# First tiles narrowed to their attended columns, one cast moved to GpSimd, and new stage orders in a transformer kernel on eight cores

## The chip, the cores and the metric

The kernel runs on the 8 cores of one Trainium2 chip. Each core computes 256 of the 2048 rows of the output; the cores exchange nothing. The metric is the device time of the slowest core in microseconds. A core has a matrix engine (TensorE, PE; its weight loads are listed as PEld), VectorE (DVE), ScalarE (ACT), GpSimd (POOL) and SyncE (SP), which issues DMAs. The engines run their own instruction lists in order and wait for one another by semaphores.

## The reference

```
x: (1, 2048, 128); xn = layernorm(x)
s = global attention of xn: 16 heads of 8, softmax over 2048 keys, then @ Wo + bo
y = xn
for i in range(6):                                  # DEPTH
    # shift_tokens: the upper 64 of 128 features come from the row before
    t = shift_tokens(y) @ Wqkv[i]                   # 128 -> 3 x 1024, 16 heads of 64
    q, k = l2norm, learned scale, rotary with x-pos scale
    a = local attention: windows of 32 rows, each sees its own and the window before
    y = a @ Wo[i] + y                               # 1024 -> 128
    z = layernorm(shift_tokens(y)) * g + b
    h, gate = (z @ W1[i] + b1[i]) in two halves of 341
    y = (h * gelu(gate)) @ W2[i] + b2[i] + y
out = x + s * silu(y)
```

All arrays are float32.

## The kernel before, in words

A row of layer i depends on its own window, the window before and one row more for the shift. So a core needs, beside its own 256 rows, 34 more rows before them for each layer that still follows. It works on a buffer of 512 rows, four tiles of 128, tiles 2 and 3 being its own. `ATTENDED[l]` is the first row whose attention output layer `l` must have: 85, 119, 153, 187, 221 and 255 for `l` = 0 to 5. Layers 0 and 1 go over tiles 0 to 3, layer 2 takes tile 0 for its keys and values alone and then tiles 1 to 3, layers 3 to 5 take tiles 1 to 3. `WORK` lists these 21 (layer, tile) pairs, `n` is a place in it. `at(n)` counts those with attention, `fed(n)` those that go through the net as well, `kv(n)` all. `windows(n)` (L860) leaves out windows of 32 rows ahead of `ATTENDED`, for the scores and for the product with the values; all that follows in a tile is done on all 128 rows. Activations lie transposed, features on partitions and rows as columns, in `XS` (layer input) and `YS` (after attention).

The program has stages: A (layer norm, projections of the global attention, to about 34 us), B (the global attention, to about 157 us), D (the six layers, to about 530 us) and E (the end). The change is in D, but for one memset in B.

In stage D one step of `n` is some 45 stages, spread over the engines:

- VectorE splits the tile's `XS` into a rounded high half and the rest (`split_x_high` L982, `split_x_low` L996: `x_hi`, `x_lo`). TensorE projects (`queries`, `keys`, `values`, L1262), each half `h` of the heads as three products: high by high, high by low, low by high. For that the weights are split too: `w_raw` into `w_hi` (VectorE, the cast of `split_share`, L973) and `w_lo` (GpSimd, the subtraction, L918), one third in each of the first three steps of a layer for the layer after it. SyncE reloads `w_raw` behind the subtraction (L906).
- ScalarE squares, VectorE sums (`sum_q`, `sum_k`) and multiplies with the rotary table (`rotate_q`, `rotate_k`, L1004), GpSimd adds the two products (`add_q`, `add_k`, L936) and multiplies with the reciprocal norms (`normalize_q`, `normalize_k`, L950), which ScalarE makes in three small instructions (`norms_q`, `norms_k`). GpSimd also makes the next tile's table (`table`, L926), once the rotations of the tile are done with the old one.
- TensorE turns q and k (`turn_queries`, `turn_keys`), ScalarE copies them (`save_qT`, `save_kT`), TensorE makes masked scores (mask L1313, scores L1318), VectorE `maxima` and `less_max`, ScalarE `exponentials`, TensorE turns them, ScalarE `save_pT`, TensorE `outputs` (L1337), which needs the values that SyncE has moved to windows (10 DMAs a tile, L892 to L895), VectorE `divide`, TensorE `turn_outputs`, ScalarE `save_oT`, TensorE `out_projection` (L1354), VectorE `residual_y` (L1075).
- The net: `centered`, `variance` on TensorE with `square_y`, `deviation` on ScalarE, `scale_y` and `gain_y` (L1098) on VectorE, `gates` and `ungated` (L1374), `gelu` with two table loads, `gated` (L1106), `down` (L1390), `residual_x` (L1111), which writes `XS` for the next layer. In tile 1 (`LAST_BEFORE`) both residuals have an extra instruction or two on one column, since the first column of tile 2 is scaled by `keepcol`.

Each engine's order is a list written out by hand, which `run` (L865) goes through once a round: an entry is a stage, the half of the heads, a lag and a counter, and in round `i` the stage is done for `n = i - lag`. So the stages of up to four tiles interleave, and the period of the rounds is the time of a step. In layers of three tiles the input of tile t in the next layer is three steps behind its input in this one.

## Time and profile before

| | |
|---|---|
| median of 3 runs | 537.7 us (537.36 to 537.82) |
| profiled execution | 538.24 us |
| its span on the slowest core (core 7) | 535.5 us |
| spans of the eight cores | 532.4 to 535.5 us, granted clock 0.973 to 0.983 |
| TensorE busy | 483.7 us, 90% of the span |
| VectorE busy | 451.5 us, 84% |
| ScalarE busy | 429.5 us, 80% |
| GpSimd busy | 271.2 us, 51% |

Busy time is that of the records; matmuls are pipelined, so records of TensorE overlap and start to start is the better measure. The same holds by some 0.04 to 0.1 us for the other engines. The time between the span and the execution's own time (2.7 us) lies around the first and the last instruction.

### The profile page before, as it was taken

What the parts mean: (1) busy time and instruction counts of PE and PEld (TensorE: products, weight loads), DVE (VectorE), ACT (ScalarE), POOL (GpSimd) and SP (SyncE); (2) the same over time, 40 slices, a digit from 0 to 9 for tenths busy, and PEclk for the clock granted to TensorE, in tenths of its full rate; (3) what the DMA queues carried; (4) which work ended last, traced back from release to release, by engine and by line L of the source; (5) the groups of instructions that cost most, each with busy time, mean ns of one, the idle gap of its engine ahead of it and who ended that gap; (6) DMA issues with size and microseconds to landing.
All of it is one profiled execution on the core that took longest, in us unless ns stands there. A gap on an engine that the chain in (4) does not pass through costs nothing. (4 is left out here: it accounts for less than half of the span.)

```text
span 535.5 us, 14157 instructions; the slowest of 8 cores (532.4 to 535.5 us)
## 1 busy us (share of the span) xinstructions
PE 483.7 (90%) x5058; PEld 354.8 (66%) x5058; DVE 451.5 (84%) x926; ACT 429.5 (80%) x885; POOL 271.2 (51%) x225
## 2 busy tenths in 40 slices
PE   0688999999789999999989789999999999999984
PEld 0454444545367877887768567777877887778763
DVE  5749799994799999999959799999999999989652
ACT  2852799997678989899868878899889888998753
POOL 5032003203668756756833788548756775656500
PEclk9998799999999999999989899999999999999995
DMA  5059701100044222322630143504324231422210
GB/s 147 1 104 251 268 5 41 52 30 2 1 119 119 62 71 71 89 80 71 180 103 1 39 121 102 172 11 119 96 75 155 80 80 40 127 80 70 56 36 10
DMA packets 24148, 44.65 MB, mean 83 GB/s; under 512 B 4752, under 2 KB 9120, under 8 KB 23696
## 3 DMA queue, kind: packets, MB, share of 16 engines
q1 hardware_dynamic: 22672, 41.89, 26.9%
q0 software_dynamic: 688, 1.41, 1.7%
q8 instruction: 41, 0.67, 0.5%
q10 hardware_dynamic: 720, 0.46, 0.4%
q14 instruction: 27, 0.22, 0.2%
HBM read 19.49 MB, written 0.13 MB: 37 GB/s over the span
## 5 line engine op out<-in xcount | busy, mean ns | idle before, releaser
L951 POOL TENSOR_TENSOR rotn<-rot,rnorm 128x512 f32<-128x512 f32 x82 | 85.5, 1044 | 58.1 <-ACT rnorm L1179 43.0
L523 DVE TENSOR_REDUCE part<-banks 128x2 f32<-128x1024 f32 x64 | 75.2, 1219 | 7.0 <-PE banks L684 6.8
L947 POOL TENSOR_TENSOR rot<-rot 128x512 f32<-128x512 f32 x40 | 51.2, 1280 | 54.5 <-DVE rot L1010 54.5
L629 ACT ACTIVATE prob<-ps_e 128x512 f32<-128x512 f32 x128 | 69.3, 598 | 6.7 <-PE ps_e L725 5.1
L1269 PE MATMUL banks<-w_hi,x_hi 128*128 128x512 f32 x120 | 58.0, 483 | 8.3 <-issue 6.2
L1010 DVE TENSOR_TENSOR rot<-banks,tab 128x256 f32<-128x256 f32 x156 | 57.9, 411 | 0.0
L1199 ACT ACTIVATE kT<-turns,halves 128x512 f32<-128x512 f32 x84 | 53.0, 687 | 5.6 <-PE turns L1258 4.9
L940 POOL TENSOR_TENSOR rot<-rot 128x512 f32<-128x512 f32 x38 | 54.9, 1444 | 1.1 <-DVE rot L1010 1.1
L1007 DVE TENSOR_TENSOR rot<-banks,tab 128x512 f32<-128x512 f32 x78 | 53.0, 679 | 0.3 <-issue 0.2
L1258 PE MATMUL turns<-ident,rotn 128*128 128x128 f32 x328 | 46.7, 275 | 5.1 <-POOL rotn L951 4.1
L1269 PE MATMUL banks<-w_hi,x_lo 128*128 128x512 f32 x120 | 47.9, 399 | 0.0
L1269 PE MATMUL banks<-w_lo,x_hi 128*128 128x512 f32 x120 | 47.7, 398 | 0.0
L1318 PE MATMUL banks<-kT,qT 128*32 128x128 f32 x1104 | 44.1, 281 | 0.0
L1258 PEld LDWEIGHTS turns<-ident,rotn 128*128 128x128 f32 x328 | 37.3, 141 | 9.4 <-POOL rotn L951 4.9
L1337 PE MATMUL turns<-big,pT 128*32 128x128 f32 x1104 | 42.5, 275 | 0.0
L1354 PE MATMUL ff<-oT,wo_sb 128*128 128x128 f32 x320 | 42.2, 275 | 0.2 <-ACT oT L1139 0.2
L725 PE MATMUL ps_e<-qs,ks 32*128 32x256 f32 x256 | 40.8, 346 | 0.8 <-ACT prob L629 0.7
L1354 PEld LDWEIGHTS ff<-oT,wo_sb 128*128 128x128 f32 x320 | 40.1, 191 | 2.0 <-ACT oT L1139 0.5
L740 PE MATMUL ps_o<-prob,vs 128*9 128x256 f32 x512 | 41.1, 396 | 0.3 <-ACT prob L629 0.3
L1318 PEld LDWEIGHTS banks<-kT,qT 128*32 128x32 f32 x1104 | 33.1, 112 | 11.4 <-issue 11.4
L725 PEld LDWEIGHTS ps_e<-qs,ks 32*128 32x128 f32 x256 | 27.1, 195 | 14.0 <-issue 7.6
L1269 PEld LDWEIGHTS banks<-w_hi,x_hi 128*128 128x128 f32 x120 | 22.8, 190 | 20.4 <-issue 11.4
(174 smaller groups left out, 1152.2 us busy)
## 6 DMA issues: line engine op xcount, KB each, us to landing
big<-big SPq DMA_DIRECT2D x120, 128.0 KB, 2.4
w_raw<-in_lqkv SPq DMA_DIRECT2D x18, 512.0 KB, 4.1
big<-big SPq DMA_DIRECT2D x80, 64.0 KB, 2.0
wo_sb<-in_lwo SPq DMA_DIRECT2D x6, 512.0 KB, 6.4
w_sb<-in_lw SPq DMA_DIRECT2D x6, 384.0 KB, 7.0
ks<-w_hi SPq DMA_DIRECT2D x8, 256.0 KB, 8.3
w_sb<-in_lw SPq DMA_DIRECT2D x6, 192.0 KB, 7.0
xin<-in_x_all SPq DMA_DIRECT2D x4, 256.0 KB, 8.5
```

The lines of the kernel that those rows point to most:

```text
L523: dve.tensor_reduce(part[:, n % 2, i // CHUNK, :, i % CHUNK:i % CHUNK + 1], ps_s[:, u % SRING], AX.X, ALU.max).then_inc(v_max, 1)
L629: act.activation(prob[:, u % PSLOTS], ps_e[:, ESLOT["exp", u] % ERING], ACT.Exp, scale=GD ** -0.5).then_inc(a_exp, 1)
L725: mm = pe.matmul(ps_e[:, r, k * OWN:(k + 1) * OWN], ks[rows, n // 2, tile * P:(tile + 1) * P], qs[rows, n // 2, :], start=True, stop=True)
L940: pool.tensor_tensor(rot[:, 0, HEADS[h]], rot[:, 0, HEADS[h]], rot2[:, 0, HEADS[h]], ALU.add).then_inc(g_addq[h], 1)
L951: pool.tensor_tensor(rotn[:, part, HEADS[h]], rot[:, part, HEADS[h]], rnorm[:, part, HEADS[h]].unsqueeze(2).broadcast_to([P, PAIRS, HD]), ...
L1007: dve.tensor_tensor(rot[:, part, HEADS[h]], x3, tab[:, 2 * part].unsqueeze(1).broadcast_to([P, PAIRS, HD]), ALU.mult)
L1010: last = dve.tensor_tensor(rot2[:, part, HEADS[h], a:a + hh], x3[:, :, b:b + hh], tab[:, 2 * part + 1, a:a + hh].unsqueeze(1).broadcast_to ...
L1199: last = act.activation(kT[:, PAIR[h], s, WIN:WIN + P], turns[:, h, :].rearrange("p (q t) -> p q t", t=P), ACT.Copy, scale=halves[:, s:s + 1])
L1258: last = pe.transpose(ps[:, h, p * P:(p + 1) * P], src[:, 2 * p:2 * p + 2, :].rearrange("p h d -> p (h d)"), ident[:])
L1269: last = pe.matmul(ps[:, h, :], a[:], b[:, l % 2, at_col:at_col + BANK], start=(k == 0), stop=(k == 2))
L1318: last = pe.matmul(ks[rows, h, p * P:(p + 1) * P], qT[:, h * (PAIRS // 2) + p, rows], kT[:, h * (PAIRS // 2) + p, :, c * WIN:c * WIN + KEY ...
L1354: last = pe.matmul(ff[:, 0:P], wo_sb[:, l % 2, q, :], oT[:, q, :], start=(q == 0), stop=(q == PAIRS - 1))
```

## The change

Three things are changed. First, a helper `live(n, j)` gives the columns of a tile from its first attended window on, and the output projection, both residuals, the layer norm and the net work on these alone: columns 64 to 127 in the first tile of layer 0, 96 to 127 in that of layer 1, 32 to 127 in layer 3, 64 to 127 in layer 4, and 96 to 127 in layer 5, which has no net. In all other tiles it is the whole tile. `YS` is set to zero whole in stage B. Second, the cast of a third of the weights to `w_hi` goes from VectorE to GpSimd, directly ahead of the subtraction, which waits for it. Third, the four lists of `run` are new.

```diff
-                dve.memset(first["YS"][DIM // 2:, 0:1], 0.0).then_inc(v_const, 1)
+                dve.memset(first["YS"][:], 0.0).then_inc(v_const, 1)
...
+        def live(n, j=0):
+
+            return slice(j * P + windows(n).start * WIN, (j + 1) * P)
+
...
                     cols = slice(share * INNER, (share + 1) * INNER)
+                    pool.wait_ge(w_in[share], 16 * (l + 1))
+                    if l >= 2:
+                        pool.wait_ge(p_v[1], kv(BEGIN[l - 1] - 1))
+                    pool.tensor_copy(w_hi[:, l % 2, cols], w_raw[:, cols]).then_inc(w_split_hi, 1)
                     pool.wait_ge(w_split_hi, SHARES * l + share + 1)
                     pool.tensor_tensor(w_lo[:, l % 2, cols], w_raw[:, cols], w_hi[:, l % 2, cols].bitcast(F32),
                                        ALU.subtract).then_inc(w_split_lo, 1)
...
-            run(((add_q, 0, 1, at), (add_k, 0, 1, kv), (normalize_q, 0, 1, at), (normalize_k, 0, 1, kv),
-                 (table, None, 0, kv), (add_k, 1, 1, kv), (normalize_k, 1, 1, kv), (add_q, 1, 0, at),
-                 (split_share, None, 1, kv), (normalize_q, 1, 0, at)))
+            run(((normalize_q, 0, 5, at), (normalize_q, 1, 5, at), (add_k, 0, 5, kv), (normalize_k, 0, 5, kv),
+                 (add_k, 1, 5, kv), (table, None, 4, kv), (normalize_k, 1, 5, kv), (split_share, None, 5, kv),
+                 (add_q, 0, 4, at), (add_q, 1, 4, at)))
...
-            def split_share(n):
-                if to_split(n):
-                    l, share = to_split(n)
-                    cols = slice(share * INNER, (share + 1) * INNER)
-                    dve.wait_ge(w_in[share], 16 * (l + 1))
-                    if l >= 2:
-                        dve.wait_ge(p_v[1], kv(BEGIN[l - 1] - 1))
-                    dve.tensor_copy(w_hi[:, l % 2, cols], w_raw[:, cols]).then_inc(w_split_hi, 1)
...
-                    dve.tensor_tensor(YS[HIGH, c + 1:c + P], ff[HIGH, 0:P - 1], XS[HIGH, c + 1:c + P], ALU.add)
+                    dve.tensor_tensor(YS[HIGH, c + a + 1:c + P], ff[HIGH, a:P - 1], XS[HIGH, c + a + 1:c + P], ALU.add)
                 else:
-                    dve.tensor_tensor(YS[HIGH, c + 1:c + P + 1], ff[HIGH, 0:P], XS[HIGH, c + 1:c + P + 1], ALU.add)
-                dve.tensor_tensor(YS[LOW, c:c + P], ff[LOW, 0:P], XS[LOW, c:c + P], ALU.add).then_inc(v_y, 1)
+                    dve.tensor_tensor(YS[HIGH, c + a + 1:c + P + 1], ff[HIGH, now], XS[HIGH, c + a + 1:c + P + 1], ALU.add)
+                dve.tensor_tensor(YS[LOW, c + a:c + P], ff[LOW, now], XS[LOW, c + a:c + P], ALU.add).then_inc(v_y, 1)
...
-                dve.tensor_tensor(yn0[:], norm[:, 0:P], rstd[:], ALU.mult).then_inc(v_yn0, 1)
+                dve.tensor_tensor(yn0[:, live(n)], norm[:, live(n)], rstd[:, live(n)], ALU.mult).then_inc(v_yn0, 1)
...
-                dve.tensor_scalar(yn[:], yn0[:], gcol[:, l:l + 1], bcol[:, l:l + 1], ALU.mult, ALU.add).then_inc(v_yn, 1)
+                dve.tensor_scalar(yn[:, live(n)], yn0[:, live(n)], gcol[:, l:l + 1], bcol[:, l:l + 1], ALU.mult, ALU.add).then_inc(v_yn, 1)
...
                 for j in range(FFT):
-                    last = dve.scalar_tensor_tensor(out=hidden[:, j, :], in0=ff[:, j * P:(j + 1) * P],
-                                                    scalar=b1col[:, 0, j, l:l + 1], in1=gate[:, j, :], op0=ALU.add,
+                    last = dve.scalar_tensor_tensor(out=hidden[:, j, live(n)], in0=ff[:, live(n, j)],
+                                                    scalar=b1col[:, 0, j, l:l + 1], in1=gate[:, j, live(n)], op0=ALU.add,
                                                     op1=ALU.mult)
                 last.then_inc(v_hid, 1)
...
-                width = P - 1 if t == LAST_BEFORE else P
+                now = live(n)
+                a = now.start
+                stop = P - 1 if t == LAST_BEFORE else P
...
-                dve.scalar_tensor_tensor(out=XS[HIGH, c + 1:c + 1 + width], in0=ff[HIGH, 0:width], scalar=bias[HIGH],
-                                         in1=YS[HIGH, c + 1:c + 1 + width], op0=ALU.add, op1=ALU.add)
-                last = dve.scalar_tensor_tensor(out=XS[LOW, c:c + P], in0=ff[LOW, 0:P], scalar=bias[LOW],
-                                                in1=YS[LOW, c:c + P], op0=ALU.add, op1=ALU.add)
+                dve.scalar_tensor_tensor(out=XS[HIGH, c + a + 1:c + 1 + stop], in0=ff[HIGH, a:stop], scalar=bias[HIGH],
+                                         in1=YS[HIGH, c + a + 1:c + 1 + stop], op0=ALU.add, op1=ALU.add)
+                last = dve.scalar_tensor_tensor(out=XS[LOW, c + a:c + P], in0=ff[LOW, now], scalar=bias[LOW],
+                                                in1=YS[LOW, c + a:c + P], op0=ALU.add, op1=ALU.add)
...
-            run(((divide, 0, 3, at), (sum_k, 0, 2, kv), (gated, None, 4, fed), (sum_k, 1, 2, kv), (divide, 1, 3, at),
-                 (residual_x, None, 4, fed), (split_x_high, None, 1, kv), (split_x_low, None, 1, kv),
-                 (rotate_k, 1, 2, kv), (sum_q, 1, 1, at), (rotate_q, 1, 1, at), (sum_q, 0, 1, at),
-                 (split_share, None, 2, kv), (residual_y, None, 3, at), (rotate_q, 0, 1, at), (maxima, 0, 2, at),
-                 (less_max, 0, 2, at), (maxima, 1, 2, at), (less_max, 1, 2, at), (scale_y, None, 3, fed),
-                 (denominators, 0, 2, at), (denominators, 1, 2, at), (gain_y, None, 3, fed), (rotate_k, 0, 1, kv)))
+            run(((sum_q, 0, 1, at), (rotate_q, 0, 1, at), (residual_y, None, 3, at), (rotate_q, 1, 1, at),
+                 (maxima, 0, 2, at), (less_max, 0, 2, at), (maxima, 1, 2, at), (less_max, 1, 2, at),
+                 (scale_y, None, 3, fed), (denominators, 0, 2, at), (gain_y, None, 3, fed), (sum_k, 0, 1, kv),
+                 (denominators, 1, 2, at), (rotate_k, 0, 1, kv), (divide, 0, 2, at), (gated, None, 3, fed),
+                 (sum_k, 1, 1, kv), (divide, 1, 2, at), (residual_x, None, 3, fed), (split_x_high, None, 0, kv),
+                 (split_x_low, None, 0, kv), (rotate_k, 1, 1, kv), (sum_q, 1, 0, at)))
         @block.scalar
...
-                act.activation(ysq[:], norm[:, 0:P], ACT.Square).then_inc(a_ysq, 1)
+                act.activation(ysq[:, live(n)], norm[:, live(n)], ACT.Square).then_inc(a_ysq, 1)
-                act.activation(logvar[:], norm[:, P:2 * P], ACT.Ln, bias=eps[:, 0:1]).then_inc(a_lnv, 1)
+                act.activation(logvar[:, live(n)], norm[:, live(n, 1)], ACT.Ln, bias=eps[:, 0:1]).then_inc(a_lnv, 1)
-                act.activation(rstd[:], logvar[:], ACT.Exp, scale=-0.5).then_inc(a_rstd, 1)
+                act.activation(rstd[:, live(n)], logvar[:, live(n)], ACT.Exp, scale=-0.5).then_inc(a_rstd, 1)
...
-                    last = act.activation(gate[:, j, :], norm[:, j * P:(j + 1) * P], ACT.Gelu,
+                    last = act.activation(gate[:, j, live(n)], norm[:, live(n, j)], ACT.Gelu,
-            run(((square_y, None, 4, fed), (norms_q, None, 2, at), (exponentials, 0, 3, at),
-                 (deviation, None, 4, fed), (square_k, 0, 2, kv), (exponentials, 1, 3, at), (save_pT, 0, 3, at),
-                 (square_k, 1, 2, kv), (save_pT, 1, 3, at), (gelu, None, 4, fed), (carry_keys, 0, 2, kv),
-                 (carry_keys, 1, 2, kv), (save_v, 1, 2, kv), (norms_k, None, 2, kv), (save_oT, 0, 3, at),
-                 (save_v, 0, 2, kv), (square_q, 1, 1, at), (save_oT, 1, 3, at), (save_qT, 0, 2, at),
-                 (square_q, 0, 1, at), (save_qT, 1, 2, at), (save_kT, 0, 2, kv), (save_kT, 1, 2, kv)))
+            run(((save_pT, 0, 2, at), (square_k, 1, 1, kv), (save_pT, 1, 2, at), (gelu, None, 3, fed),
+                 (carry_keys, 1, 1, kv), (save_v, 1, 1, kv), (save_oT, 0, 2, at), (norms_k, None, 1, kv),
+                 (save_v, 0, 1, kv), (save_qT, 0, 1, at), (square_q, 1, 0, at), (save_oT, 1, 2, at),
+                 (square_q, 0, 0, at), (save_qT, 1, 1, at), (save_kT, 0, 1, kv), (save_kT, 1, 1, kv),
+                 (carry_keys, 0, 0, kv), (norms_q, None, 0, at), (square_y, None, 2, fed), (exponentials, 0, 1, at),
+                 (deviation, None, 2, fed), (square_k, 0, 0, kv), (exponentials, 1, 1, at)))
...
-                    last = pe.matmul(ff[:, 0:P], wo_sb[:, l % 2, q, :], oT[:, q, :], start=(q == 0), stop=(q == PAIRS - 1))
+                    last = pe.matmul(ff[:, live(n)], wo_sb[:, l % 2, q, :], oT[:, q, live(n)], start=(q == 0), stop=(q == PAIRS - 1))
...
-                pe.matmul(norm[:, 0:P], center[:], YS[:, t * P:(t + 1) * P], start=True, stop=True).then_inc(p_mu, 1)
+                pe.matmul(norm[:, live(n)], center[:], YS[:, live(n, t)], start=True, stop=True).then_inc(p_mu, 1)
-                pe.matmul(norm[:, P:2 * P], mean_w[:], ysq[:], start=True, stop=True).then_inc(p_var, 1)
+                pe.matmul(norm[:, live(n, 1)], mean_w[:], ysq[:, live(n)], start=True, stop=True).then_inc(p_var, 1)
-                    last = pe.matmul(ps[:, j * P:(j + 1) * P], w1_sb[:, l % 2, a, j * P:(j + 1) * P], yn[:], start=True,
+                    last = pe.matmul(ps[:, live(n, j)], w1_sb[:, l % 2, a, j * P:(j + 1) * P], yn[:, live(n)], start=True,
...
-                    last = pe.matmul(ff[:, 0:P], w2_sb[:, l % 2, j, :], hidden[:, j, :], start=(j == 0),
+                    last = pe.matmul(ff[:, live(n)], w2_sb[:, l % 2, j, :], hidden[:, j, live(n)], start=(j == 0),
-            run(((queries, 1, 1, at), (turn_queries, 0, 2, at), (queries, 0, 1, at), (out_projection, 0, 3, at),
-                 (turn_queries, 1, 2, at), (turn_keys, 0, 2, kv), (out_projection, 1, 3, at), (turn_keys, 1, 2, kv),
-                 (scores, 0, 2, at), (centered, None, 3, fed), (scores, 1, 2, at), (variance, None, 3, fed),
-                 (keys, 0, 1, kv), (turn_probabilities, 0, 2, at), (keys, 1, 1, kv), (turn_probabilities, 1, 2, at),
-                 (outputs, 0, 2, at), (gates, None, 3, fed), (ungated, None, 3, fed), (outputs, 1, 2, at),
-                 (values, 1, 1, kv), (down, None, 3, fed), (values, 0, 1, kv), (turn_outputs, 0, 2, at),
-                 (turn_outputs, 1, 2, at)))
+            run(((keys, 0, 2, kv), (turn_probabilities, 0, 3, at), (keys, 1, 2, kv), (turn_probabilities, 1, 3, at),
+                 (gates, None, 4, fed), (ungated, None, 4, fed), (outputs, 0, 3, at), (outputs, 1, 3, at),
+                 (values, 1, 2, kv), (turn_outputs, 0, 3, at), (down, None, 4, fed), (values, 0, 2, kv),
+                 (turn_outputs, 1, 3, at), (turn_queries, 0, 2, at), (queries, 1, 1, at), (queries, 0, 1, at),
+                 (out_projection, 0, 3, at), (turn_queries, 1, 2, at), (turn_keys, 0, 2, kv),
+                 (out_projection, 1, 3, at), (turn_keys, 1, 2, kv), (scores, 0, 2, at), (centered, None, 3, fed),
+                 (scores, 1, 2, at), (variance, None, 3, fed)))
```

The rest of the diff is of the same kind.

## Rows read from the trace of the kernel before

**Rows 1.** Timeline of VectorE, `x_hi`: start us, length us, engine, line, operation.

```profile
358.81 0.23 DVE L994 CAST x_hi<-XS 128x128 fp32r<-128x128 f32 x1
...
376.65 0.23 DVE L994 CAST x_hi<-XS 128x128 fp32r<-128x128 f32 x1
...
394.94 0.23 DVE L994 CAST x_hi<-XS 128x128 fp32r<-128x128 f32 x1
```

**Rows 2.** Timeline of TensorE's products, one step.

```profile
359.47 0.47 PE L1269 MATMUL banks<-w_hi,x_hi 128*128 128x512 f32 x1
...
361.38 1.05 PE L1354 MATMUL ff<-oT,wo_sb 128*128 128x128 f32 x8
362.27 1.04 PE L1258 MATMUL turns<-ident,rotn 128*128 128x128 f32 x8
...
370.10 0.65 PE L1258 MATMUL banks<-ident,probD 128*128 128x128 f32 x4
370.69 1.07 PE L1337 MATMUL turns<-big,pT 128*32 128x128 f32 x24
371.69 0.94 PE L1374 MATMUL norm<-yn,w_sb 128*128 128x128 f32 x6
...
375.03 0.83 PE L1390 MATMUL ff<-hidden,w_sb 128*128 128x128 f32 x6
```

**Rows 3.** Timeline of VectorE.

```profile
299.37 1.16 DVE L1098 TENSOR_SCALAR yn<-yn,gcol,bcol 128x128 f32<-128x128 f32 x1
...
340.33 1.17 DVE L1001 TENSOR_TENSOR x_lo<-XS,x_hi 128x128 fp32r<-128x128 f32 x1
...
359.07 0.29 DVE L1001 TENSOR_TENSOR x_lo<-XS,x_hi 128x128 fp32r<-128x128 f32 x1
...
363.53 0.97 DVE L980 CAST w_hi<-w_raw 128x1024 fp32r<-128x1024 f32 x1
...
370.19 0.63 DVE L1063 TENSOR_REDUCE den<-probD 128x8 f32<-128x512 f32 x1
...
370.98 0.34 DVE L1098 TENSOR_SCALAR yn<-yn,gcol,bcol 128x128 f32<-128x128 f32 x1
```

**Rows 4.** Timeline of GpSimd.

```profile
299.41 1.04 POOL L951 TENSOR_TENSOR rotn<-rot,rnorm 128x512 f32<-128x512 f32 x1
...
340.31 1.04 POOL L951 TENSOR_TENSOR rotn<-rot,rnorm 128x512 f32<-128x512 f32 x1 [2.38 <-ACT rnorm L1179]
...
359.42 1.05 POOL L951 TENSOR_TENSOR rotn<-rot,rnorm 128x512 f32<-128x512 f32 x1 [2.32 <-ACT rnorm L1179]
360.80 0.74 POOL L934 TENSOR_TENSOR tab<-rope_sb,scales 128x256 f32<-128x256 f32 x1 [0.33 <-DVE rot L1010]
361.50 1.28 POOL L947 TENSOR_TENSOR rot<-rot 128x512 f32<-128x512 f32 x1
362.91 1.04 POOL L951 TENSOR_TENSOR rotn<-rot,rnorm 128x512 f32<-128x512 f32 x1
363.91 1.72 POOL L940 TENSOR_TENSOR rot<-rot 128x512 f32<-128x512 f32 x1
365.59 2.36 POOL L923 TENSOR_TENSOR w_lo<-w_raw,w_hi 128x1024 fp32r<-128x1024 f32 x1
...
377.27 1.04 POOL L951 TENSOR_TENSOR rotn<-rot,rnorm 128x512 f32<-128x512 f32 x1 [2.33 <-ACT rnorm L1179]
```

**Rows 5.** Groups by line: line, operation, shapes, count, busy us, mean ns.

```profile
L1106 DVE SCALAR_TENSOR_TENSOR hidden<-ff,b1col,gate 128x128 f32<-128x128 f32 x57 | 16.5, 345 | 6.3 <-PE ff L1374 3.0 <-issue 1.6 <-ACT gate L1240 1.2
...
L508 POOL MEMSET big<- 128x1024 f32 x1 | 1.0, 951 | 18.5 <-DVE mcols L534 18.5
```

**Rows 6.** Timeline of TensorE's weight loads.

```profile
337.28 0.19 PEld L1269 LDWEIGHTS banks<-w_hi,x_hi 128*128 128x128 f32 x1 [0.20 <-issue]
337.39 0.19 PEld L1269 LDWEIGHTS banks<-w_lo,x_hi 128*128 128x128 f32 x1
```

**Rows 7.** Timeline of ScalarE, the first of the norms of k.

```profile
376.30 0.30 ACT L1173 ACTIVATE clamped<-ssum,tiny 128x16 f32<-128x16 f32 x1
```

More of the change, by code:

```diff
@@ L1114, in residual_x @@
                 bias = b2col[:, l:l + 1]
-                width = P - 1 if t == LAST_BEFORE else P
+                now = live(n)
+                a = now.start
+                stop = P - 1 if t == LAST_BEFORE else P
                 dve.wait_ge(p_w2, fed(n))
```

## The prediction

> **What bounds the kernel now.** I read the table of busy shares first: TensorE 90%, VectorE 84%, ScalarE 80%, GpSimd 51%, so no engine stands out. Then the timelines of each engine over one stretch of the layer stage, because the 20 steps of that stage repeat one pattern, and the shares over a span don't say which wait ends last. The length of a step is read from one `x_hi` to the next: 17.84 us (358.81 to 376.65), and 18.29 us (376.65 to 394.94) where the residual of the tile before the core's own columns adds two one-column instructions [rows 1]. In the regular step TensorE has hardly a gap: queries at 359.47, output projection at 361.38, outputs at 370.69, gates at 371.69, down at 375.03 [rows 2]. It waits for others only a few tenths at a time, as ahead of outputs 0, which start 0.59 us after the four transposes at 370.10, though four instructions take 0.44 us at the rate of eight in 0.89 (361.38 to 362.27) [rows 2]. So TensorE carries the period, and the path that closes the loop is down, `residual_x`, `x_hi`, `x_lo`, queries: `x_lo` ends at 359.36 and queries start at 359.47 [rows 2, 3]. VectorE is next: it has the cast in most steps, and still reaches `x_lo` in time.
>
> The third view is VectorE against GpSimd. The same 128x128 subtraction into `x_lo` takes 0.29 us at 359.07 and 1.17 us at 340.33, where GpSimd's 1.04 us `normalize_k` has started 0.02 us ahead of it; it ends 0.13 us behind that. The 0.34 us `gain_y` takes 1.16 us at 299.37, beside a GpSimd instruction that runs 299.41 to 300.45. The cast at 363.53 takes 0.97 us, though it may only begin as the GpSimd instruction of 362.91 ends at 363.95, and GpSimd's next add then shows 1.72 us instead of 1.28 [rows 3, 4]. These VectorE instructions and a GpSimd instruction exclude each other for a whole instruction. The Trainium skill (SBUF — State Buffer, "Who interferes with whom") states this as an exclusive lock on a shared port pair, for two-port modes and for two SBUF inputs. By that rule, the trace agrees, the waits go to whichever comes second.
>
> **The change part by part.** *Cast to GpSimd.* It takes 15 casts of 0.97 us from VectorE [rows 3]. VectorE isn't what a step waits for, so I give this zero on the path; if it were, it would be 15 x 0.97 = 14.6 us. On GpSimd the cast has no row. Below it lies a memset of the same 1024 columns, 0.95 us [rows 5]; above it the two-input subtraction of 1024 columns, 2.36 us [rows 4]. I take 1.07, near the memset, as one operand less is read, and 0.13 for the wait on its own semaphore that GpSimd shows between 361.50 + 1.28 and 362.91 [rows 4]. GpSimd is idle half of the time, so the length alone costs nothing; where the instructions lie does (below). The DMAs of `w_raw` and the moves of `v` keep their places behind the same semaphores, whose subtraction ends near where it did.
>
> *Narrow tiles.* Five first tiles are projected on 64, 32, 96, 64 and 32 of 128 columns, four of them go through the net. On TensorE the full instructions come to 0.89 us for eight (361.38 to 362.27), 0.11 each [rows 2]. If that went with the columns, 2.75 tiles of 16 and 2.0 tiles of 22 instructions of 0.11 us would save 4.8 + 4.8 = 9.6 us. But the stationary side keeps 128 columns, and two weight loads with no product between them to wait for start 0.11 us apart (337.28, 337.39) [rows 6]: the loads alone fill the 0.11. I take zero. The Trainium skill (TensorE: Matmul & The Clock Gate, "LDWEIGHTS") gives a load as its columns over 1.2 GHz, 107 ns for 128; by that rule narrowing the moving side saves nothing, and by the array's streaming alone it would save the 9.6. VectorE's and ScalarE's shares get shorter: a 128-column gating instruction is 345 ns [rows 5], of which I estimate some 1 ns a column (0.63 us for the 512 columns of 370.19 [rows 3]), so half a tile is 3 x 0.07 there and as much again in the residuals; behind TensorE this shows only in the loop's tail, 0.1 to 0.2 us in two tiles that are near it. I take 0.3 in all.
>
> *`YS` set to zero whole* is half a us on VectorE early in the previous stage, where it waits for the first keys: zero.
>
> *Orders.* Lags between stages are the same once the lists are turned against each other. What changes: on TensorE `turn_queries 0` goes ahead of queries 1, the gates and the other half of the net ahead of outputs 0, `turn_outputs 0` ahead of down. On VectorE `gain_y` goes ahead of denominators 1, `sum_k 0` forward, `rotate_q 0` ahead of `residual_y`. On ScalarE a carry of keys leaves the tail after the gelu and goes with `norms_q` ahead of `square_y`, and `save_oT 0` goes ahead of `norms_k`. On GpSimd the table goes behind `add_k 1`, and both halves of q behind the split. Gates fill the hole ahead of outputs 0: 0.59 - 0.44, less what the later ysq gives back, is -0.13 us a step. Against it, down now has `values 0`, `turn_outputs 1` and `turn_queries 0` between itself and queries 1; I find `x_lo` 0.04 us too late. A step is then 17.84 - 0.13 + 0.04 = 17.75 us, and 18 full steps give -1.6 us. `normalize_k 0` starts at 377.27, 0.97 us behind the norms at 376.30 [rows 4, 7], that is 17.80 us into the step; with one carry out of the norms' way and one copy in it I put it at 17.90. That is 0.25 us before queries 1 instead of 0.05 (359.42 against 359.47 [rows 2, 4]), so in the five steps with the extra columns a blocked `x_lo` comes free earlier against queries 1: -0.3 each with rounding, -1.5 us.
>
> Sum: -1.6 - 1.5 - 0.3 = -3.4 us. The profiled execution took 538.24 us (span 535.5 and 2.7 around it); 538.24 - 3.4 = 534.8. It lies 0.5 above the median of 537.7, so I say **534.3 us**.
>
> **Where it can turn.** After the change GpSimd has no pause from `add_k 1` to `normalize_q 1` in a step that splits weights. Take the start of `turn_queries 0` as 0. `x_lo` starts at +0.07 instead of -0.40, so what followed `rotate_k 1` at 360.80 (1.33) starts at 1.80. Then add 1.24, table 0.70, normalize 1.00, cast 1.20, subtraction 2.33, two adds 2.48: `normalize_q 0` starts at 10.75 [rows 4]. `gain_y` stood at 370.98, 11.51; without the 0.79 us of denominators 1 (370.19 to 370.98) and 0.05 later it comes at 10.77 [rows 3]. It is needed by gates, at about 11.12. These two meet within my error.
>
> **Rivals.** (1) *`gain_y` loses the port.* If `normalize_q 0` is first, `gain_y` ends at 10.75 + 1.04 + 0.13 = 11.92 and gates start 0.8 late; if it only meets the tail of an add, 0.3 late. With 0.54 on average in the 15 casting steps that is +8.1 us: 534.3 + 8.1 = 542.4. It decides from the point where GpSimd's instruction starts ahead of `gain_y` and ends over 0.2 behind its start. For it: no pause on GpSimd there, and the row at 299.37 [rows 3]. Against: 0.1 us of phase avoids most of it. A late TensorE would also bring `x_lo` under `normalize_k 0` in regular steps, 0.66 more in some: up to 548. (2) *Part of the steps meet*, as phases differ between layers: some 3 us lost, 537.5, no difference. (3) *The products shorten with the columns*, or VectorE was the bound after all: -9.6, or the part of 14.6 that TensorE's gaps allow, near 17.1 us a step at best: 524 to 529. Against: the two loads 0.11 us apart [rows 6], and TensorE's nearly unbroken starts [rows 2].
>
> **How the numbers follow.** Forecast 0.42; rival 1 0.34; rival 2 0.14; rival 3 0.10. The profile can't give the meeting of `gain_y` nearer than 0.2 us, hence both signs: the forecast's own range is 532.5 to 536. The range 529.5 to 544 leaves out the best of rival 3 and the worst of rival 1. A difference under 0.2% (1.1 us) can't be told from none; faster is the forecast and rival 3, less an edge, slower is rival 1 with a share of rival 2: 0.49, 0.14, 0.37.
>
> **What would show it.** Step from `x_hi` to `x_hi` of 17.7 to 17.8; `gain_y` at 0.34 us, not near 1, in casting steps; cast on GpSimd near 1.07; output projections of narrow tiles still 0.11 us an instruction; `x_lo` of 1.1 us only in the steps with extra columns. The prediction is wrong if `gain_y` is blocked in most steps, if the eight narrow products take clearly under 0.89, or if TensorE gets gaps over 0.5 us elsewhere.

## The result, and the profile after

Time after: 543.95 us, median of 4 runs (543.9 to 544.35). The kernel before, beside it on the same chip, took 537.76 us (4 runs, 537.36 to 540.21). The ratio is 1.0105, 95% interval 1.0068 to 1.0142: **slower by 1.1%**, some 6 us. The forecast was 534.3 us; rival 1, which ends slower, had 542.4. In some executions the cores of one die or of both are several per cent slower at a lower granted clock, and the medians and ratios here leave those executions out.

The page of the kernel after, span and busy shares. Nothing here tells why: TensorE's busy time is what it was (484.5 us for 483.7), and its share is a point lower because the span is longer.

```profile
span 542.4 us, 14157 instructions; the slowest of 8 cores (538.8 to 542.4 us)
...
PE 484.5 (89%) x5058; PEld 357.2 (66%) x5058; DVE 450.1 (83%) x911; ACT 431.3 (80%) x885; POOL 279.5 (52%) x240
```

The step from one `x_hi` to the next answers [rows 1]. The timeline of VectorE after, on the slowest core (start us, length us), first one of the early steps and then the step that stands where [rows 1] has its regular one:

```profile
189.85 0.20 DVE L1064 RECIPROCAL rdenD<-den 128x8 f32<-128x8 f32 x1
189.97 0.89 DVE L1099 TENSOR_SCALAR yn<-yn,gcol,bcol 128x128 f32<-128x128 f32 x1
...
361.83 0.23 DVE L993 CAST x_hi<-XS 128x128 fp32r<-128x128 f32 x1
362.09 0.29 DVE L1000 TENSOR_TENSOR x_lo<-XS,x_hi 128x128 fp32r<-128x128 f32 x1
...
372.64 0.20 DVE L1064 RECIPROCAL rdenD<-den 128x8 f32<-128x8 f32 x1
373.10 0.59 DVE L1099 TENSOR_SCALAR yn<-yn,gcol,bcol 128x128 f32<-128x128 f32 x1 [0.26 <-issue]
...
380.02 0.23 DVE L993 CAST x_hi<-XS 128x128 fp32r<-128x128 f32 x1
380.28 1.01 DVE L1000 TENSOR_TENSOR x_lo<-XS,x_hi 128x128 fp32r<-128x128 f32 x1
```

This regular step with a cast takes 18.19 us (361.83 to 380.02), not 17.84 and not my 17.75. `gain_y` takes 0.59 us here and 0.89 in the early step; of 19 it takes over 0.5 us 13 times, up to 1.08, where the kernel before had one [rows 3]. The `x_lo` at 380.28 is held up in a regular step, which the kernel before never had.

The timeline of GpSimd after, the same two steps; it answers [rows 4]:

```profile
189.73 2.05 POOL L959 TENSOR_TENSOR rotn<-rot,rnorm 128x512 f32<-128x512 f32 x2
...
363.72 1.28 POOL L955 TENSOR_TENSOR rot<-rot 128x512 f32<-128x512 f32 x1 [0.37 <-DVE rot L1009]
...
366.63 1.04 POOL L929 CAST w_hi<-w_raw 128x1024 fp32r<-128x1024 f32 x1
367.75 2.37 POOL L931 TENSOR_TENSOR w_lo<-w_raw,w_hi 128x1024 fp32r<-128x1024 f32 x1
370.07 2.54 POOL L948 TENSOR_TENSOR rot<-rot 128x512 f32<-128x512 f32 x2
372.56 2.05 POOL L959 TENSOR_TENSOR rotn<-rot,rnorm 128x512 f32<-128x512 f32 x2
...
380.11 1.04 POOL L959 TENSOR_TENSOR rotn<-rot,rnorm 128x512 f32<-128x512 f32 x1 [2.38 <-ACT rnorm L1182]
```

In the early step `normalize_q` 0 starts at 189.73 and `gain_y` at 189.97, 0.12 us behind the start of the reciprocal; it ends at 190.86, just behind `normalize_q` 0 (the first of the two instructions in that row, 189.73 + 1.05). In eleven of the 13 held-up cases the start of `normalize_q` 0 lies between 0.24 us ahead of `gain_y` and 0.01 us behind it. The later step is a mild case: `gain_y` starts only at 373.10, 0.46 us behind the reciprocal, and ends at 373.69, behind `normalize_q` 0 (372.56 + 1.05). The idle 0.26 us ahead of it is not GpSimd's doing, as the same pause stands there in e1 below; what makes it isn't shown. And the `normalize_k` 0 of 380.11 is 0.17 us ahead of `x_lo`.

Being a little ahead doesn't always save `gain_y`. Here it starts with `normalize_q` 0 or just ahead of it, while GpSimd's add before that still runs for 0.04 us, and it waits for the whole of `normalize_q` 0:

```profile
245.64 1.08 DVE L1099 TENSOR_SCALAR yn<-yn,gcol,bcol 128x32 f32<-128x32 f32 x1
...
244.40 1.28 POOL L948 TENSOR_TENSOR rot<-rot 128x512 f32<-128x512 f32 x1
245.64 2.04 POOL L959 TENSOR_TENSOR rotn<-rot,rnorm 128x512 f32<-128x512 f32 x2
```

TensorE after, and then the waits of its weight loads between 160 and 494 us (us in total, times, longest):

```profile
362.01 0.60 PE L1261 MATMUL turns<-ident,rotn 128*128 128x128 f32 x4
...
372.68 0.64 PE L1261 MATMUL banks<-ident,probD 128*128 128x128 f32 x4
373.75 0.94 PE L1377 MATMUL norm<-yn,w_sb 128*128 128x128 f32 x6 [0.42 <-DVE yn L1099]
```

```profile
PEld norm L1377 <- DVE yn L1099: 7.7, 12, 0.7
```

Gates start 1.07 us after the four transposes (372.68 to 373.75), where outputs 0 stood 0.59 us after them in [rows 2], and the wait is for `yn`, in 12 of the steps, 7.7 us in all.

### The profile page after: what moved, and what is told of

It reads as the page before. It is cut to its first block and busy times, and to the rows that moved or that the text cites. A ratio compares the mean times of both kernels' runs of the same rounds, so it can differ in the third digit from the quotient of the medians.

```text
span 542.4 us, 14157 instructions; the slowest of 8 cores (538.8 to 542.4 us)
## 1 busy us (share of the span) xinstructions
PE 484.5 (89%) x5058; PEld 357.2 (66%) x5058; DVE 450.1 (83%) x911; ACT 431.3 (80%) x885; POOL 279.5 (52%) x240
## 5 line engine op out<-in xcount | busy, mean ns | idle before, releaser
L955 POOL TENSOR_TENSOR rot<-rot 128x512 f32<-128x512 f32 x40 | 51.2, 1280 | 70.9 <-DVE rot L1009 70.8
L1261 PE MATMUL turns<-ident,rotn 128*128 128x128 f32 x328 | 47.6, 278 | 5.3 <-POOL rotn L959 4.0
L948 POOL TENSOR_TENSOR rot<-rot 128x512 f32<-128x512 f32 x38 | 48.1, 1282 | 4.4 <-DVE rot L1009 4.4
L1357 PE MATMUL ff<-oT,wo_sb 128*128 128x128 f32 (+3 forms) x320 | 41.6, 274 | 1.1 <-issue 1.1
L1340 PE MATMUL turns<-big,pT 128*32 128x128 f32 x1104 | 39.0, 274 | 0.0
L1035 DVE TENSOR_REDUCE ssum<-sqD 128x8 f32<-128x512 f32 x38 | 26.1, 686 | 14.6 <-ACT sqD L1149 14.6
```

What stands on the lines that cost most here:

```text
L948: pool.tensor_tensor(rot[:, 0, HEADS[h]], rot[:, 0, HEADS[h]], rot2[:, 0, HEADS[h]], ALU.add).then_inc(g_addq[h], 1)
L955: pool.tensor_tensor(rot[:, 1, HEADS[h]], rot[:, 1, HEADS[h]], rot2[:, 1, HEADS[h]], ALU.add).then_inc(g_addk[h], 1)
L1261: last = pe.transpose(ps[:, h, p * P:(p + 1) * P], src[:, 2 * p:2 * p + 2, :].rearrange("p h d -> p (h d)"), ident[:])
L1357: last = pe.matmul(ff[:, live(n)], wo_sb[:, l % 2, q, :], oT[:, q, live(n)], start=(q == 0), stop=(q == PAIRS - 1))
```

## The experiments

Most steps repeat within 0.05 us from core to core, so one table can hold them. The exceptions are the 7th and 8th, where the clock falls on some cores (last section), and single steps in which a meeting goes one way on some cores and the other way on the rest (e1's 17th takes 17.7 or 18.6 us). An "edge step" is one that ends with the extra one-column instructions (18.29 us in the kernel before). "18 steps" is the time from the second to the last `x_hi` of the stage on the core where it was shortest; "first" and "15th" are steps of these. "Held up" counts, on that core, the `gain_y` over 0.5 us, and then the `x_lo`, `x_hi` and edge additions (`XS<-edge`) over 0.5 us. "Before" is the kernel before, timed beside it.

| kernel | time, us | before, us | ratio (95%) | 18 steps | first step | 15th step | held up: gain_y; x |
|---|---|---|---|---|---|---|---|
| before | 537.8 | | | 322.2 | 17.79 | 17.80 | 1; 5 |
| after | 543.95 | 537.8 | 1.0105 (1.0068 to 1.0142) | 330.2 | 18.07 | 18.89 | 13; 12 |
| e1_gain_psum | 532.9 | 538.7 | 0.9909 (0.9877 to 0.994) | 318.7 | 17.34 | 17.61 | 0; 5 |
| e2_cast_dve | 542.6 | 538.7 | 1.0063 (1.0041 to 1.0085) | 327.6 | 18.12 | 18.23 | 4; 7 |
| e3_wide | 545.25 | 538.7 | 1.0115 (1.0089 to 1.0142) | 331.0 | 18.15 | 18.89 | 13; 12 |
| e8_gates_late | 544.33 | 538.7 | 1.0098 (1.0066 to 1.013) | 329.4 | 17.64 | 18.74 | 13; 13 |
| e9_before_psum | 537.5 | 538.0 | 1.0 (0.997 to 1.0029) | 322.3 | 17.80 | 17.83 | 0; 5 |
| e4_before_narrow | 534.36 | 538.0 | 0.9935 (0.9906 to 0.9964) | 319.5 | 17.65 | 17.79 | 1; 3 |
| e7_cast_pool_old_orders | 532.05 | 538.0 | 0.9883 (0.9846 to 0.992) | 318.8 | 17.64 | 17.80 | 1; 3 |
| e6_gain_wait | 528.83 | 538.0 | 0.9819 (0.9778 to 0.986) | 314.8 | 17.31 | 17.65 | 0; 0 |
| e5_before_wait | 532.79 | 537.8 | 0.9893 (0.9849 to 0.9938) | 317.9 | 17.80 | 17.80 | 1; 0 |
| e13_orders_alone | 541.86 | 537.8 | 1.0068 (1.0036 to 1.01) | 326.6 | 18.08 | 18.18 | 0; 5 |
| e10_old_orders_best | 528.79 | 537.8 | 0.9821 (0.9781 to 0.9861) | 316.5 | 17.65 | 17.80 | 0; 0 |
| e14_gain_early | 526.66 | 537.8 | 0.979 (0.9747 to 0.9833) | 313.3 | 17.31 | 17.49 | 0; 0 |

### The held-up gain_y (e1, e9, e8)

**e1_gain_psum**, to the changed kernel:

```
-        yn0 = sb("yn0", [P, P])
+        yn0 = norm[:, FFT * P:BANK]      # PSUM instead of SBUF
```

> The changed kernel with one difference: scale_y writes yn0 into a free part of the same PSUM bank instead of into SBUF, so gain_y no longer reads SBUF and writes SBUF. Theory L (gain_y is held up by GpSimd instructions and passes it on to gates): over 0.34 us the 19 gain_y add up to 7.4 us in the changed kernel; all of it should go from gain_y (each near 0.3 to 0.4 us whatever GpSimd does), and some 7 us from the time: 537. Rival O (the new orders cost the time elsewhere, and the wait at gates only uncovers slack): gain_y gets short, but the time stays within 2 us of 544, and TensorE's waits turn up at another line.

Measured 532.9 us, 0.9909 of before, against 1.0105 for the changed kernel: by the ratios some 10.5 us, more than the 7 of theory L, and in its direction. The 18 steps are 11.5 us shorter (330.2 to 318.7). VectorE and GpSimd, the same place as above, in this kernel:

```profile
370.79 0.20 DVE L1064 RECIPROCAL rdenD<-den 128x8 f32<-128x8 f32 x1
371.25 0.41 DVE L1099 TENSOR_SCALAR yn<-norm,gcol,bcol 128x128 f32<-128x128 f32 x1 [0.26 <-issue]
...
370.71 2.05 POOL L959 TENSOR_TENSOR rotn<-rot,rnorm 128x512 f32<-128x512 f32 x2
```

GpSimd's instruction starts 0.54 us ahead of `gain_y`, as in the changed kernel, and `gain_y` takes 0.41 us beside it; all 19 take 0.29 to 0.41. So the two don't exclude each other once the input of `gain_y` lies in PSUM; rival O fell. The Trainium skill (SBUF — State Buffer, "Who interferes with whom") lists `tensor_scalar` among the operations that can take the shared port pair in a two-port mode, and says that a VectorE instruction outside those modes with at most one SBUF input doesn't contend. By that rule both lengths come out, the trace agrees (0.89 us at 189.97 with its input in SBUF, 0.41 at 371.25 with it in PSUM).

**e9_before_psum**, the same edit in the kernel before:

> The kernel before with the one difference of the run with yn0 in PSUM: scale_y writes yn0 into the norm bank, nothing else. In the kernel before only one gain_y of 19 was held up (1.16 us instead of 0.34) and TensorE waited 2.5 us in all for yn. Theory L (the 10 us that yn0 in PSUM brought to the changed kernel are the held-up gain_y alone, and the new orders without it are better than the old ones by 0.4 us a step): 0.5 to 1.5 us faster than before, regular step 17.7 to 17.85 us. Rival G (yn0 in PSUM is worth the same under any order): 529 to 531, regular step near 17.4.

Ratio 1.0, the 18 steps 322.3 us for 322.2: the edit by itself is worth nothing, and rival G fell. Theory L's 0.5 to 1.5 us for the one held-up `gain_y` isn't seen either.

**e8_gates_late**, to the changed kernel, TensorE's list:

```
-                 (gates, None, 4, fed), (ungated, None, 4, fed), (outputs, 0, 3, at), (outputs, 1, 3, at),
+                 (outputs, 0, 3, at), (gates, None, 4, fed), (ungated, None, 4, fed), (outputs, 1, 3, at),
```

> The changed kernel with the four outputs instructions of half 0 ahead of gates and the other half of the net again, on TensorE alone. gain_y keeps its place and its meeting with GpSimd, but TensorE asks for it about 0.5 us later. Theory L (the price of a blocked gain_y is paid only where gates wait for it): TensorE's wait ahead of gates shrinks from some 0.5 us a step to near 0.1, against 0.1 us a step lost again at outputs 0; in sum 3 to 5 us faster than the changed kernel, 539 to 541. Rival O (the wait at gates only uncovers slack): no change, or slower by the 0.13 us a step that the new place of gates was to bring, 544 to 546.

The time is rival O's, 544.33, but its reason isn't: the wait did go, as L says, and the first step falls from 18.07 to 17.64. VectorE, GpSimd and TensorE in one of its late steps of 18.73 us:

```profile
416.56 1.13 DVE L1000 TENSOR_TENSOR x_lo<-XS,x_hi 128x128 fp32r<-128x128 f32 x1
...
428.05 0.95 DVE L1099 TENSOR_SCALAR yn<-yn,gcol,bcol 128x128 f32<-128x128 f32 x1
...
429.57 0.94 PE L1377 MATMUL norm<-yn,w_sb 128*128 128x128 f32 x6
...
435.25 1.04 POOL L959 TENSOR_TENSOR rotn<-rot,rnorm 128x512 f32<-128x512 f32 x1 [2.19 <-ACT rnorm L1182]
...
435.29 1.14 DVE L1000 TENSOR_TENSOR x_lo<-XS,x_hi 128x128 fp32r<-128x128 f32 x1
```

`gain_y` ends at 429.00, gates start at 429.57 and wait for nothing. But `x_lo` loses to `normalize_k` 0 by 0.04 us, and again in the next step; from the 12th to the 18th of the 19 tiles it is `x_lo` each time, or in an edge tile `x_hi`. Queries start late, all behind them moves with `normalize_k` 0, and the next tile meets it at the same distance. What gates gave, `x_lo` and `x_hi` took, for the most part: the 8th step is longer too, 16.6 us or more on every core for 15.7, which wasn't followed.

### The held-up x_lo (e6, e5)

**e6_gain_wait**: e1, and on GpSimd ahead of `normalize_k` 0

```
+                if h == 0 and n + 1 < STEPS:
+                    pool.wait_ge(v_xlo, kv(n + 1))
```

> The changed kernel with yn0 in PSUM, and GpSimd's normalize_k 0 of each step waiting until x_lo of the next step is written, so that x_lo is never the one that comes second. In the run with yn0 in PSUM four x_lo took 1.01 to 1.14 us instead of 0.29 (3.2 us in all). Theory L: every x_lo takes 0.29 us, the edge steps drop from 18.09 to near 17.6, and the time falls by 2 to 4 us against the run with yn0 in PSUM: 529 to 532. Rival K (normalize_k 0 is itself near the path of turn_keys 0 or of GpSimd's chain, so that what x_lo wins is lost there): no gain, 532 to 536.

All `x_lo` of the 18 steps take 0.29 us, the time is 528.8, 4.1 under e1 (18 steps: 3.9 less), at the far end of theory L. The step behind an edge step falls from 18.47 to 17.70, the edge step itself stays at 18.09, where I had expected the gain.

**e5_before_wait**: the same wait in the kernel before.

> The kernel before with one wait added on GpSimd: normalize_k 0 of a step starts only when x_lo of the next step is written. Theory X (in the kernel before, x_lo of the five steps behind an edge step is held up for 0.88 us by normalize_k 0, and queries with it): all x_lo take 0.29 us, the five steps of 18.74 us drop to some 17.9 (in the changed orders the same wait took 18.47 to 17.70), 4 us in all: 533.5 to 535. Rival K (what queries gain, turn_keys 0 loses, since normalize_k 0 ends later): no gain, 537 to 539.

532.8 us, 0.9893: the five steps behind an edge step, four of 18.7 and one of 18.46, are each 0.87 us shorter, 4.3 us in the 18 steps. Two lines alone were worth 1%, in a kernel whose page shows GpSimd idle half of the time.

### The parts by themselves (e4, e3, e7, e2, e13)

**e4_before_narrow** and **e3_wide**: e4 gives the kernel before the narrow tiles (and the zeroed `YS`), e3 takes them from the changed one:

```
-            return slice(j * P + windows(n).start * WIN, (j + 1) * P)      # e3, in live()
+            return slice(j * P, (j + 1) * P)
```

> The orders and the cast of the kernel before; narrow first tiles and the zeroed YS of the change alone. My forecast for these parts: TensorE zero, VectorE and ScalarE 0.3 us in all: 0 to 0.5 us faster than before. Making the tiles wide again in the changed kernel cost about 1 us of 545, so by that run 1 us faster. Rival N (products shorten with the columns): 2 to 9.6 us faster; the eight narrow products of an output projection would start in clearly less than 0.89 us.

> The changed kernel with all tiles projected and sent through the net on their 128 columns again; cast, zeroed YS and orders as changed. My forecast of zero for the narrow tiles on TensorE and 0.3 us in all: the same time as the changed kernel, or up to 0.5 us more. Rival N (products and ScalarE/VectorE shares shorten with the columns and the end feels it): 2 to 9.6 us more than the changed kernel.

In the changed kernel wide tiles cost 0.5 to 1.3 us (0.8 in the 18 steps), near my 0.3. In the kernel before narrow ones bring 0.65%, 2.7 us in the 18 steps: by the time alone that is rival N's range, but not through TensorE. Groups of the output projection in the changed kernel (count, busy us, mean ns): the product of 32 columns is 9 ns shorter than that of 128, where a fourth of the length would be 69. From the first start of eight to the last are 0.70 us with 32 columns and 0.78 with 128.

```profile
L1357 PE MATMUL ff<-oT,wo_sb 128*128 128x128 f32 x240 | 31.6, 275 | 1.1 <-issue 1.1
...
L1357 PE MATMUL ff<-oT,wo_sb 128*128 128x32 f32 x32 | 3.9, 266 | 0.0
```

What the tiles brought is seen at the first tile that is an edge tile as well. First VectorE and GpSimd before, then the same step with narrow tiles:

```profile
394.94 0.23 DVE L994 CAST x_hi<-XS 128x128 fp32r<-128x128 f32 x1
395.20 1.16 DVE L1001 TENSOR_TENSOR x_lo<-XS,x_hi 128x128 fp32r<-128x128 f32 x1
...
395.17 1.04 POOL L951 TENSOR_TENSOR rotn<-rot,rnorm 128x512 f32<-128x512 f32 x1 [2.38 <-ACT rnorm L1179]
```

```profile
397.61 0.31 DVE L1130 SCALAR_TENSOR_TENSOR XS<-ff,b2col,YS 64x96 f32<-64x96 f32 x1
...
398.39 0.29 DVE L1005 TENSOR_TENSOR x_lo<-XS,x_hi 128x128 fp32r<-128x128 f32 x1
...
398.40 1.18 POOL L955 TENSOR_TENSOR rotn<-rot,rnorm 128x512 f32<-128x512 f32 x1 [2.29 <-ACT rnorm L1187]
```

Before, GpSimd is first by 0.03 us and `x_lo` takes 1.16. With the residual's two instructions some 0.03 us shorter each, `x_lo` is first by 0.01 us, takes 0.29, and GpSimd's takes 1.18 instead. The step behind it is 17.87 instead of 18.74. Two of five held-up `x_lo` go that way; they and the shorter edge steps (18.05 and 17.89 for 18.29) are 2.4 of the 2.7 us.

**e7_cast_pool_old_orders**: e4 with the cast on GpSimd.

```
+                    pool.tensor_copy(w_hi[:, l % 2, cols], w_raw[:, cols]).then_inc(w_split_hi, 1)
                     pool.wait_ge(w_split_hi, SHARES * l + share + 1)
...
-                 (split_share, None, 2, kv), (residual_y, None, 3, at), (rotate_q, 0, 1, at), (maxima, 0, 2, at),
+                 (residual_y, None, 3, at), (rotate_q, 0, 1, at), (maxima, 0, 2, at),
```

> The orders of the kernel before, with narrow tiles, zeroed YS and the cast on GpSimd. It tells whether the regular step of 17.33 us seen with yn0 in PSUM is owed to the orders or to the 0.97 us taken from VectorE. Theory O (orders): the regular step stays at 17.7 to 17.85 us, and since the cast puts GpSimd's add of q 0 at about 370.0 to 371.3 against gain_y at 370.98, gain_y is held up by 0.3 us or so in casting steps: 538 to 541. Rival V (VectorE's relief): steps of 17.3 to 17.5 us, 530 to 534.

532.05 us, 0.9883. Theory O's steps (the regular ones 17.64 to 17.87, but for three with a held-up `x_lo` and two short ones about the tile that is keys and values alone) with rival V's time. The meeting with `gain_y` that O counted on doesn't come, it is held up once as before. The cast brings 0.8 us in the 18 steps and about 1 us ahead of them: the first `x_hi` of these steps starts at 159.8 us on the earliest core, where e4 has 160.9 and the kernel before 160.6. That is most of the 2.3 us between the medians of e4 and e7. In the stage's very first tile VectorE seems to be the path, with the cast on it: the step just ahead of the 18 takes 16.11 us in e7 and 16.75 in e4. VectorE of the kernel before, core 3:

```profile
151.19 0.99 DVE L980 CAST w_hi<-w_raw 128x1024 fp32r<-128x1024 f32 x1
152.10 0.68 DVE L1007 TENSOR_TENSOR rot<-banks,tab 128x512 f32<-128x512 f32 x1
```

**e2_cast_dve**: the changed kernel with the cast on VectorE again, at this place in its list. **e13_orders_alone**: e2 with the edits of e1 and e3, which leaves of the change the orders alone, with `yn0` in PSUM.

```
-            run(((sum_q, 0, 1, at), (rotate_q, 0, 1, at), (residual_y, None, 3, at), (rotate_q, 1, 1, at),
+            run(((sum_q, 0, 1, at), (rotate_q, 0, 1, at), (split_share, None, 2, kv), (residual_y, None, 3, at), (rotate_q, 1, 1, at),
```

> The changed kernel with the cast of w_hi back on VectorE (ahead of residual_y, as it stood before). GpSimd's chain from rotate_k 1 to normalize_q 0 is then 1.1 us shorter. Theory C (the cast's 1.04 us on GpSimd is the cause, through the phase of normalize_q 0 against gain_y): the time returns to 536 to 538. Theory L2 (any of GpSimd's instructions will do: with the chain 1.1 us earlier it is normalize_q 1 that meets gain_y, 0.2 us ahead of it by my sum): gain_y stays near 1 us in more than half of the steps with a cast, VectorE has 0.97 us more in each, and the time stays at 543 to 546.

> The new stage orders alone, with yn0 in PSUM so that no gain_y is held up; cast on VectorE and wide tiles as in the kernel before. It sizes the term of my sum that I gave 0.09 us a step. Theory O (the orders are worth about 0.4 us in a regular step once gain_y is free, by cast and width untouched): regular step 17.35 to 17.5 us instead of 17.80, 534 to 536.5. Rival C (the regular step of 17.33 us also needs the cast off VectorE): regular step 17.7 to 17.8, 537 to 539.

Both theories of e2 missed: `gain_y` takes over 0.5 us four times only (0.45 to 0.47 six times more), so C is right that the phase goes, and the time is 542.6 all the same. e13 says why. No `gain_y` is held up there, and the first step is 18.08 us where e1, with the cast on GpSimd, has 17.34. Waits of TensorE's weight loads between 160 and 490 us, of e13 and then of e1:

```profile
PEld banks L1277 <- DVE probD L1061: 8.4, 26, 0.6
```

```profile
PEld banks L1272 <- DVE probD L1056: 3.8, 17, 0.4
```

With the new order VectorE's chain `rotate_q` 0, cast, `residual_y`, `rotate_q` 1, `maxima`, `less_max` reaches TensorE's keys and transposes late. The orders alone are 4.4 us slower in the 18 steps (322.2 to 326.6), beyond rival C. So the orders need the cast off VectorE, and with the cast on GpSimd they need a `gain_y` that can't be held up.

### Old against new orders, and one step further (e10, e14)

**e10_old_orders_best**: e7 with `yn0` in PSUM and the wait of e6. **e14_gain_early**: e6 with VectorE's list changed:

```
-   (scale_y, None, 3, fed), (denominators, 0, 2, at), (gain_y, None, 3, fed), (sum_k, 0, 1, kv),
+   (scale_y, None, 3, fed), (gain_y, None, 3, fed), (denominators, 0, 2, at), (sum_k, 0, 1, kv),
```

> The old orders with narrow tiles, cast on GpSimd, yn0 in PSUM and the wait of normalize_k 0 for x_lo. Against the same four with the new orders (528.8) it tells what the new orders are worth when no VectorE instruction is held up. Theory O (the new orders keep 0.3 to 0.4 us in some of the regular steps): three held-up x_lo go, 0.8 us each, one gain_y 0.4: 529 to 530, a little above the new orders' 528.8. Rival N (without collisions the old orders are as good or better): 526 to 528.5.

> The best run so far (528.8: changed kernel, yn0 in PSUM, normalize_k 0 behind x_lo) with gain_y directly behind scale_y, ahead of denominators 0. TensorE still waits 2.8 us in all for yn there (0.25 us a regular step). Theory P (TensorE carries the regular step, so its wait goes into the time): 2 to 3 us less, 526 to 527, regular steps near 17.1. Rival D (the denominators, 0.4 us later, make the division and the turned outputs late, or the next wait of TensorE takes its place): 528 to 530.

e10 takes 528.79 us, just under theory O's range, and e6 528.83: no difference in the time, though the new orders have 1.7 us less in the 18 steps (316.5 to 314.8). e14 takes 526.66 us, 0.979 of before, the fastest. P's time held, its steps of 17.1 didn't: the first step stays at 17.31, the gain is 0.1 to 0.2 us in most others and 0.54 in the 12th, in sum 1.5 in the 18. (In the 8th the clock fell on all cores, for 0.5 us more than in e6.) What bounds the steps of 17.3 us wasn't followed.

## Why the prediction was wrong

**Orders, −1.6 us.** The net worth of the new orders is −1.7 us in the 18 steps when nothing is held up (e10 to e6), near my −1.6. But that is luck: I had 0.09 us in each of 18 steps, and it is 0.34 in the first step (17.65 to 17.31), 0.07 to 0.34 in thirteen others, nothing in the 7th, and the 8th, 9th and 12th are 0.61, 0.13 and 0.20 longer. The edge term (−1.5) has no separate support: in e1 an edge step and the one behind it are together 0.47 us shorter than before (18.09 + 18.47 to 18.29 + 18.74), as its first step alone is.

**The meeting of gain_y, the step that failed.** The forecast took `normalize_q` 0 at 10.75 and `gain_y` at 10.77 behind the start of `turn_queries` 0, so by its own sum GpSimd was first, and it still put nothing for the meeting into the -3.4. With that start at 362.01 the trace after has `normalize_q` 0 at 10.55, and 0.12 us behind the reciprocal of 372.64, where `gain_y` starts in other steps, is 10.75. GpSimd's chain was 0.20 earlier than I had it, 0.09 in its start (1.71 for 1.80) and 0.11 in its sum (363.72 to 372.56 is 8.84 for 8.95). What I called within my error was decided by it, and in the other steps the two meet as well (eleven of 13 within 0.24 us). My argument against rival 1, that 0.1 us of phase avoids most of it, fails on a row that I showed: the `gain_y` of 299.37 starts 0.04 us ahead of the instruction of 299.41 and is held up all the same, as GpSimd is busy with the subtraction before it until 299.45, here in the kernel before:

```profile
297.08 2.37 POOL L923 TENSOR_TENSOR w_lo<-w_raw,w_hi 128x1024 fp32r<-128x1024 f32 x1
```

With GpSimd busy without a pause, as it is after the change, a little phase doesn't make `gain_y` safe. (A slip beside it: the `x_lo` of 340.33 ends 0.15 us behind GpSimd's instruction by the rows shown, not 0.13.)

Rival 1 was the case that happened, and I gave it less (0.34) than the forecast (0.42). Its price was 8.1 us for 15 steps of 0.54; freeing `gain_y` gives back 11.5 us in the 18 steps. The term mis-sized is what a held-up `gain_y` drags along: the first step, where nothing else is held up, is 0.73 longer than in e1, but the last four are 1.28, 1.45, 1.29 and 0.74 longer, since there `x_lo` or `x_hi` comes under `normalize_k` 0 as well or instead (12 such meetings, 5 in e1). Rival 1 named that behind its sum and left it out of its 8.1. That its 542.4 lies near the measured 543.95 is in part luck: it had 4.7 us in all, where the 18 steps are 8.0 longer and some 2 us came off outside them.

**Cast, zero on the path.** Length 1.04 us for my 1.07, 1.12 with its wait for 1.20. Zero missed in two places. In the first tile it lay on the path, and gave about 1 us ahead of the 18 steps, and 0.8 in them (e7). And under the new orders it isn't off the path: with it back on VectorE the first step is 0.74 us longer (18.08 in e13, 17.34 in e1) and the 18 are 7.9 us longer, of which some 0.8 are the wide tiles that e13 has as well. I had tested it against the old order of VectorE and added it to the new one.

**Narrow tiles, zero on TensorE and −0.3 elsewhere.** TensorE: nearly as argued from [rows 6], 266 ns for 275. The 0.3 was mis-sized: 2.7 us under the old orders, since 0.06 us ahead of `x_lo` takes two of them from under `normalize_k` 0; some 0.8 under the new ones (e3). I had the five held-up `x_lo` in the rows and priced the narrow residuals without them.

**The sum, by runs**, in the 18 steps: 322.2 before, −2.7 narrow (e4), −0.8 cast (e7), +11.5 new orders, which is 330.2. With nothing held up those orders would be −1.7. Outside the steps the time falls by about 2 us. On the earliest cores 0.8 of it lies ahead of them (160.6 to 159.8), where the cast was; behind them the time goes with the clock in the last tile (below), and what each gives to the medians isn't shown.

## What to carry to other kernels

Where two engines exclude each other for whole instructions, an order has no price of its own: look for each place where the start of one lies within some tenths of a microsecond of the other's, or where one engine has no pause, and take away the meeting (an input in PSUM, a wait that fixes who goes first) rather than count on the phase. Two such edits, a few lines, took the changed kernel from 1.0105 to 0.9819 of before; the new orders are worth 0.3% at best with them (1.7 us), and cost 2% without. And an edit that costs nothing under the old order has to be costed again under the new one, since the new one may have spent the same slack.

## What the runs showed of the hardware that I had not expected

**Hundredths of a microsecond decide 0.87 us.** The rows of 395.17 and 398.39 above: `x_lo` second by 0.03 us takes 1.16, first by 0.01 it takes 0.29.

**VectorE's cast has two lengths.** VectorE's cast of 1024 columns takes 0.68 us in e13, where no GpSimd instruction runs beside it, where [rows 3] had 0.97; in the kernel before the mean of 15 is 0.98. One of the 15 in e13:

```profile
364.98 0.68 DVE L984 CAST w_hi<-w_raw 128x1024 fp32r<-128x1024 f32 x1
```

**The clock falls on some cores only.** Windows of the kernel before, core 7 and then core 0: us, TensorE's busy time (count), granted clock, DMA share, GB/s.

```profile
274.00:278.00 4.00, 1.99 (x32) 0.95 0.48 130
278.00:282.00 4.00, 4.00 (x55) 0.63 0.34 93
...
274.00:278.00 4.00, 1.98 (x17) 1.00 0.56 148
278.00:282.00 4.00, 4.00 (x75) 1.00 0.39 102
```

Both cores have half of TensorE idle between 274 and 278 us; on core 7 the granted clock then falls to 0.63 over 4 us, on core 0 it doesn't. The step is 20.03 us on the one and 18.45 on the other. Falls are seen in the last tile too, where six products take 1.65 us at a granted clock of 0.50, the slower of the two levels (1.2 GHz), and 0.94 at 1.00. TensorE before, then e4:

```profile
524.15 1.65 PE L1374 MATMUL norm<-yn,w_sb 128*128 128x128 f32 x6 [1.51 <-DVE yn L1098]
```

```profile
525.34 0.94 PE L1382 MATMUL norm<-yn,w_sb 128*128 128x128 f32 x6 [1.50 <-DVE yn L1104]
```

Before, 7 of 8 cores show 1.65 there, in e4 none, after the change one, in e6 seven; the idle time ahead is 1.5 us in all, 1.6 in e6. From the last `x_hi` to the end of the span the seven cores take 48.5 to 49.3 us and the eighth 47.6; in e4 they take 47.5 to 48.3. Why a kernel falls on one side or the other stays open. Since the slowest core is the time, such falls can move it by 1 to 2 us (an estimate from the 1.6 us of the step above and these ends), which may be why e10 and e6 agree in it though their steps don't.
